# A macaron block on one core: unread TensorE matmuls issued into four waits of its queue

## The edit

A helper issues `count` matmuls of bf16 ones (128 x 128 stationary, 512 columns moving) into a PSUM bank. Every one starts its own accumulation, and nothing reads the results. Calls of it are put at waits of TensorE's queue: in the first routing and the first expert, in attention's preparation, in the last routing, and behind the last scatter ahead of the second expert stage. No other instruction changes.

```diff
+        def keep_busy(to, count):
+
+            for _ in range(count):
+                nc.tensor.matmul(to.rearrange("p (t k) -> p t k", k=P), onesb[:],
+                                 onesb[:, None, :].broadcast_to([P, 4, P]), start=True, stop=True)
...
                 table(0)
                 table(1)
+                keep_busy(bank[7], 13)
...
                     up(c, 0, q, e)
+                    if warm:
+                        keep_busy(y_bank[1], 10)
                     if first:
                         transposes(e, q, use, 1)
                     up(c + 1, 1, q, e)
...
                 pe.wait_ge(slot_ok, 1)
+                keep_busy(bank[7], 12)
                 transposes(0, 0, 0, 0)
+                keep_busy(bank[7], 3)
                 pe.wait_ge(s_cdve, 3)
-                expert(0, 0, 0, True, True)
+                expert(0, 0, 0, True, True, True)
...
-                for name in PRO[:4]:
+                pe.wait_ge(v_ones, 1)
+                keep_busy(bank[6], 12)
+                pe.wait_ge(x1_ok, 1)
+                keep_busy(bank[6], 4)
+                pe.wait_ge(f_chain, 2)
+                keep_busy(bank[6], 4)
+                norm_task(pro_at, "x_t0", 0)
+                keep_busy(bank[6], 2)
+                for name in PRO[1:4]:
                     norm_task(pro_at, name, 0)
+                keep_busy(bank[6], 6)
...
+                    if NM1 <= m < NM1 + 2:
+                        pe.wait_ge(st_evac, 4 * PAIRS)
+                        keep_busy(bank[6], 2)
+                    if m > NM1 + 3:
+                        keep_busy(bank[6], 2)
...
+                spare = ring[3 - SLOT["score", NS - 1] - SLOT["score", NS - 2]][:, 1, :]
+                WARM = {"r_rk0": 4, "o_p1": 2, "r_t1": 16, "r_lg1": 3, "r_rk1": 9}
                 for u in range(NU - LAG, NU):
                     values((NG * B - 1) % 2, NG * B - 1, u)
                     if u == NU - LAG:
+                        keep_busy(spare, 6)
                         late_task("r_t0")
                 for name in TAIL[1:]:
+                    keep_busy(spare, WARM[name] if name in WARM else 0)
...
+                pe.wait_ge(scattered[0], 16 * TOPK * T * B)
+                keep_busy(spare, 15)
```

More of the change, by code:

```diff
@@ L1202, in down, with expert @@
                     i.then_inc(dn_full, 1)
-                def expert(e, q, use, more, first=False):
+                def expert(e, q, use, more, first=False, warm=False):
                     c = NC * e
```

## What the kernel has to compute

```python
x = x + 0.5 * ffn(layernorm(x), gate_w, c_fc, fc_bias, c_proj, proj_bias)
x = x + attn(layernorm(x), wq, bq, wk, bk, wv, bv, wo, bo)
x = x + 0.5 * ffn(layernorm(x), gate_w, c_fc, fc_bias, c_proj, proj_bias)

def ffn(...):          # top 2 of 8 experts, capacity int(1.25 * n * 2 / 8) = 1280 rows each
    logits = xt @ gate_w; top_logits, top_idx = top_k(logits, 2)
    ...                # rank of each token in its expert; those past the capacity are dropped
    h = gelu(expert_batches @ c_fc + fc_bias)
    out = combine(h @ c_proj + proj_bias)
```

## The kernel as it stood

| what | value |
|---|---|
| median of 3 runs | 1020.65 us (1020.26 to 1021.42) |
| the profiled execution | 1020.99 us, its span 1019.2 us |
| mean granted TensorE clock over the span | 0.905 |
| PE busy | 820.8 us (81%) |
| DVE / ACT / POOL busy | 601.6 / 523.0 / 489.3 us |
| granted clock, 60 to 70 us / 70 to 80 us / 80 to 90 us | 0.50 / 0.76 / 1.00 |
| granted clock, 220 to 225 us / 225 to 245 us / 245 to 250 us | 0.99 / 0.50 / 0.62 |
| granted clock, 255 to 260 us / 260 to 265 us / 270 to 290 us | 0.56 / 0.76 / 0.50 |
| granted clock, 795 to 800 us / 800 to 805 us / 805 to 845 us | 1.00 / 0.68 / 0.50 |
| granted clock, 845 to 850 us / 850 to 990 us | 0.89 / 1.00 |

### Profiler output for the unedited kernel

How to read it: one execution, slowest core, us unless ns; L and a number is a source line. 1 busy time by engine, 2 the same in 40 slices (tenths; PEclk the granted TensorE clock), 3 DMA queues, 4 the chain that set the end, 5 groups by cost and what they waited for, 6 DMA issues and landing times. The chain is left out here.

```text
span 1019.2 us, 18079 instructions
## 1 busy us (share of the span) xinstructions
PE 820.8 (81%) x6599; PEld 445.0 (44%) x6599; DVE 601.6 (59%) x1237; ACT 523.0 (51%) x841; POOL 489.3 (48%) x686
## 2 busy tenths in 40 slices
PE   8469999963878888988878888888888509999990
PEld 7437877841223223332323323333232307787780
DVE  7931121223788878887778888778774423234235
ACT  6323243342347766787566877566766303433330
POOL 6047456415755552665477432662125552545453
PEclk9769999996669999999799999999999758999995
DMA  7215576531454161531533415241202124423236
GB/s 201 81 27 151 146 195 171 150 113 40 148 139 137 31 193 34 167 89 30 174 86 96 138 31 158 79 113 56 58 8 89 48 66 149 136 78 101 74 138 232
DMA packets 96186, 110.81 MB, mean 109 GB/s; under 512 B 12280, under 2 KB 68764, under 8 KB 96105
## 3 DMA queue, kind: packets, MB, share of 16 engines
q1 hardware_dynamic: 84968, 89.25, 29.9%
q0 software_dynamic: 9216, 17.98, 6.8%
q10 hardware_dynamic: 1920, 2.51, 0.7%
HBM read 57.86 MB, written 52.89 MB: 109 GB/s over the span
## 5 line engine op out<-in xcount | busy, mean ns | idle before, releaser
L1907 DVE TENSOR_REDUCE m_blk<-banks 128x8 f32<-128x1024 f32 (+1 forms) x320 | 348.3, 1114 | 63.8 <-PE banks L1511 51.7
L1828 ACT ACTIVATE pt<-banks 128x1024 f32<-128x1024 f32 (+3 forms) x384 | 300.4, 811 | 136.5 <-PE banks L1495 134.2
L1543 PE MATMUL banks<-pt,vs 128*32 128x512 f32 (+3 forms) x1536 | 171.2, 519 | 7.2 <-POOL pt L2256 3.8
L1495 PE MATMUL banks<-qb,kp 64*128 64x512 bf16 (+3 forms) x768 | 129.1, 342 | 50.1 <-DVE m_blk L1907 46.2
L2256 POOL TENSOR_SCALAR_AFFINE_SELECT pt<-pt 128x512 f32<-128x512 f32 x128 | 81.5, 637 | 176.9 <-ACT pt L1828 176.6
L1511 PE MATMUL banks<-kp,qa 64*128 64x128 bf16 (+4 forms) x1152 | 123.3, 288 | 20.8 <-ACT pt L1828 11.7
L849 POOL DMA_INDIRECT xe<-xn_rows,slot_tok x80 | 79.9, 999 | 94.2 <-PE banks L1190 37.2
L675 POOL DMA_INDIRECT y_tab<-ys,ids x70 | 68.0, 972 | 81.3 <-DVE ys L635 64.2
L1106 ACT ACTIVATE he<-banks,b_up 128x512 f32<-128x512 f32 (+1 forms) x96 | 57.9, 616 | 90.0 <-PE banks L1190 89.6
L1511 PEld LDWEIGHTS banks<-kp,qa 48*128 48x128 bf16 (+1 forms) x1152 | 45.5, 97 | 127.6 <-ACT pt L1828 87.2
L585 ACT ACTIVATE hT<-banks,bfc 128x512 f32<-128x512 f32 (+1 forms) x96 | 56.2, 615 | 84.8 <-DVE bfc L607 48.8
(11 more groups left out here) (344 smaller groups left out, 1127.5 us busy)
## 6 DMA issues: line engine op xcount, KB each, us to landing
bucket<-zero SPq DMA_DIRECT2D x16, 660.0 KB, 5.6
qb<-q_stack SPq DMA_DIRECT2D x32, 192.0 KB, 3.5
qa<-q_stack SPq DMA_DIRECT2D x30, 192.0 KB, 3.6
kp<-k_stack SPq DMA_DIRECT2D x30, 192.0 KB, 4.2
q_stack<-qp SPq DMA_DIRECT2D x18, 256.0 KB
k_stack<-kq SPq DMA_DIRECT2D x18, 256.0 KB
y_slots<-ye SPq DMA_DIRECT2D x16, 256.0 KB, 2.5
mid<-x SPq DMA_DIRECT2D x8, 512.0 KB, 3.4
```

The costliest lines, as they stand in the source:

```text
L1495: i = nc.tensor.matmul(ring[SLOT["score", 2 * u + pair]][:, s, 0:w], kp[g][rows_s, pair, kb * P:(kb + 1) * P], qb[par][rows_s, pair, q0:q0 ...
L1543: i = nc.tensor.matmul(o_bank[VW * h:VW * h + VW, q:q + w], vs[par][:, kb, h, :], pt[u % PTS][:, h, 0:w], start=u in (0, SECOND), stop=u i ...
L1828: nc.scalar.activation(pt[u % PTS][:, 2 * pair:2 * pair + 2, 0:w], ring[SLOT["score", 2 * u + pair]][:, :, 0:w], ACT.Exp, scale=SCALE).the ...
L1907: nc.vector.tensor_reduce(dst, ring[slot][:, :, 0:blocks * P].rearrange("p s (j k) -> p s j k", k=P), AX.X, ALU.max).then_inc(m_done, 1)
```

## Expected

It took TensorE's critical work behind waits, at clock 0.50, as the time to win, and VectorE's maxima as hiding gains from 265 us. Gains of 2.6, 2.5, 2.8 and 2.0 sum to 9.9 us; less 1 us: 1011.8 us, between 1007.5 and 1016.5.

## On the chip

The kernel needs nearly the same time, 0.43% less.

The changed kernel takes 1016.22 us (median of 20 runs, 1010.65 to 1019.11) against 1021.03 us of the kernel before (median of 20 runs, 1014.33 to 1025.33) on the same chips. The ratio, estimated from the runs, is 0.9957, with a 95% interval of 0.9941 to 0.9973: faster by 0.4%, 4.4 us of 1021 (the two medians lie 4.8 us apart). The forecast was 1011.8 us. The profiled execution took 1015.42 us, its span 1013.6 us, 5.6 us less than the span before.

The account below looks back on a forecast made before the run.

Parts of the forecast that it names:

- The idea: At TensorE's waits: added matmuls fit in, keep the clock at 1.00, and real matmuls behind take about half their time.
- three of the four places: First expert stage 2.6 us, last routing 2.8 us and second expert stage 2.0 us, each forecast as gained.
- The step that failed: Attention's preparation: q and k projections and transposes of both halves at full clock, counted as 2.5 us gained.
- The step as it was put: Preparation: from 265 us VectorE's maxima are nearly gapless and hide any TensorE gain, so only 2.5 us counted.
- the case in which the clock does not rise at all: Waits overfilled by 2 us in last routing, 3 before first expert, 3 among maxima: about 1027 us; slower had 0.06.
- that term: Preparation's 2.5 us: q projection from 2.07 to about 1.1 us, plus transposes, k projection and the second half's same work.
- First expert: forecast 2.6 us: First expert stage: eight up matmuls from 5.99 to 3.60 us, with the transposes ahead of them 2.6 us gained.
- Last routing: forecast 2.8 us: Last routing: output projection (2.07 us), transposes (1.09 us), logits, two earlier transpose sets and the scatter gain 2.8 us.
- Second expert stage: forecast 2.0 us: Second stage: sixteen up matmuls from 8.07 to about 7 us, transposes ahead gaining as much: 2.0 us.
- What was taken off for overfilled waits: 1 us deducted: at 0.31 us each, 16 matmuls ahead of the last transposes take 5.0 us in a 4.82 us wait.

Follow-up runs that it names:

- second profile: The changed kernel run once more without any edit, against the kernel before: 1016.09 us against 1022.21, ratio 0.9936 (0.9911 to 0.9961).

## Review

### Why the prediction was right about the clock and wrong about one of four places

The kernel became 4.4 us faster (0.4%) where 8.9 us were forecast; its median of 1016.22 us lies at the slow edge of the forecast range of 1007.5 to 1016.5. The idea was that TensorE's clock is low behind a wait, and that matmuls which nobody reads, issued into the wait, raise it for the real ones. That held in three of the four places, which gained 6.6 us of the 7.4 forecast for them. The step that failed is the fourth, attention's preparation: forecast 2.5 us faster, measured 1.45 us slower in the profile of the change and 0.98 us slower in a second profile of it. By the first profile that is 4.0 us less than was forecast for it.

**The main cause.** The preparation finds row maxima: TensorE computes blocks of scores and VectorE reduces each. In the second half of the tokens three such blocks follow the diagonal ones, and the change puts two unread matmuls behind each of the first two. VectorE was waiting for TensorE there, the granted clock was 0.50, and each pair held TensorE for 0.97 us. VectorE's three maxima, before in one row of 3.49 us, came 1.71 and 1.51 us apart, and from the first diagonal block to the first score of the sweep it took 21.28 instead of 18.88 us. With the matmuls and their wait taken out of only these two places it took 18.88 us again; with all matmuls among the maxima out and the waits left in, 19.04 us, and no part of that lay behind the waits. The low clock alone is not the cause: in a kernel with its added matmuls ahead of the second half and none among the maxima, where the clock fell as early (0.6 us behind VectorE's first maximum, 0.5 with the change), VectorE took 9.69 us from its first maximum to its unbroken run of 11, against 11.81 us with the change and 9.41 before. So these four matmuls cost 2.1 to 2.4 us.

**The step as it was put.** The forecast said that from 265 us on VectorE's maxima are nearly gapless and hide any gain of TensorE. That is true of the run of 11 maxima behind the projection of v: it takes 11.46 us with ten pairs of added matmuls among its inputs or without any. It is not true of the three maxima ahead of it. The first of them had waited 0.49 us for TensorE already in the profile before, and behind them VectorE stood idle for 0.40 us until v's projection. So VectorE was nearly gapless on average, busy for 8.8 of 10 us from 265 to 275 us, and still TensorE was the later one at both ends of these three. The forecast did name matmuls among the maxima that overfill their waits, at 3 us, but only in the case in which the clock does not rise at all. The clock rose in the other places; here it stood at 0.50 from 263.2 to 276.8 us.

**What the rest of that term was.** The first half of the preparation gained 0.95 us (7.45 to 6.50 us), and 1.4 us in the second profile of the change. The second half gained nothing: from the stacked matmuls to the diagonal maxima 16.31 us before and 16.31 after, with the projection of q at 2.07 us in both, as the clock was back at 0.50 when it began. The projection of k is not on the path there: it took 1.91 us in the first profile of the change and 1.08 us in the second, and the stretch 16.31 us in both. The forecast had booked the second half, with the k projection, too. Filling ahead of it with seven more matmuls, and one behind its transposes, brought its projections to full clock (1.13 us for q), and the stretch became 17.34 us: four of the added ones ran at the low clock ahead of the transposes, in 1.89 us, and the transposes no longer had to wait for VectorE but for them.

**First expert: forecast 2.6 us, measured 3.0.** The second up group fell from 5.99 to 3.70 us and the transposes ahead of it came earlier too. TensorE is busy from there on, and the rest of the stage kept its length (168.09 and 168.06 us), so all of it reached the next stage. A second profile of the change shows 2.3 us, with the first up group at 3.33 instead of 1.97 us: it was still partly at the low clock.

**Last routing: forecast 2.8 us, measured 1.9, and 2.2 in the second profile.** Output projection, transposes and logits all ran at full clock (2.07 to 1.16 us for the first). The nine matmuls ahead of the last ranks ran at the low clock in the first profile, took 3.71 us in a wait of 2.75 us and cost about 0.7 us of the ranks; at full clock, in the second profile, they took 2.10 us, and the ranks came 3.77 us after the logits' start in place of 4.50. GpSimd then sets the limit: ahead of its scatter of the second half it stood idle for 1.36 us before, for 0.81 us in the first profile of the change and for 0.30 us in the second, as between any two of its scatters. With that gap gone, TensorE's ranks have no wait of GpSimd left to shorten.

**Second expert stage: forecast 2.0 us, measured 1.7.** Transposes and first 16 up matmuls fell from 10.42 to 8.72 us. The 15 added matmuls took 5.97 us, in a load that lasts longer, and ended 0.47 us ahead of the first real transposes.

**What was taken off for overfilled waits: 1 us, from a cost of 0.31 us for one added matmul.** At full clock the 16 ahead of the last transposes took 3.62 us and began 0.216 us apart, and left 1.37 us of their wait; nothing was lost there. The 0.31 us came from rows in which matmuls of 128 and of 32 rows take turns, each with weights of its own, and that was the wrong row for a series of one shape. At the low clock the nine ahead of the ranks took 3.71 us, and most of them began 0.427 us apart. The Trainium skill, TensorE: Matmul & The Clock Gate, section "Wait — 56ns, not 53.3ns?", gives 426.7 ns from start to start for 512 columns with the array cold and 215.7 ns warm; the trace agrees with both.

**Is it the clock?** With the 145 matmuls kept in number and place but cut to 16 columns, the granted clock stayed at 0.50 in the last routing and the wait behind it, the first up groups behind the waits took 5.40 and 7.64 us (3.70 and 7.03 with 512 columns), and the kernel took 1023.36 us, ratio 1.0022 (0.9996 to 1.0049) to the kernel before. So in the total neither the awake queue nor the added waits give anything. In the first expert's stretch alone 1.3 of the 3.0 us came with the short ones too, and the last routing lost 1.3; whether that is their effect or the scatter of the clock is not shown.

**The sum.** By the profiles: first expert -2.99, preparation +1.45, last routing -1.92, second stage -1.70, sweep -0.31 and -0.13 for the rest, together -5.6 us, the difference of the spans. The sweep's share is within its scatter: its instructions are the same, and it took between 511.99 and 516.53 us in the eight profiles. That scatter is also why the totals decide little here. The three kernels without any matmuls among the maxima had the longest sweeps, 514.78 to 516.53 us, yet the kernel before, which has none either, had 512.74, and the one without only the two pairs 512.75; whether a gain in the preparation can be lost inside the sweep is left open by this. With the two pairs taken out the profile's stretches give 3.0, 1.0, 2.2 and 1.7 us, 7.9 us in all or a ratio of 0.992; measured was 0.9929 (0.9902 to 0.9955). That the median without the two pairs lies 2.4 us under that of the change is not shown: it lay 1.35 us under it, with overlapping intervals.

### What to carry to other kernels

Unread matmuls that hold TensorE's clock pay where TensorE waits for something that its own queue does not delay (a gather, a load, another engine's chain), and where the real work behind the wait is on the path. Price each at the low clock, here 0.43 us for 512 columns in a series and 0.49 in a pair between other matmuls, against the shortest wait at that place, since the clock may not have risen when they run. Between two instructions whose results another engine is waiting for they were a plain loss here, and a busy share over some microseconds does not tell which those are: look at that engine's idle time ahead of each one.

### What the runs showed of the hardware that was not expected

The clock fell, and stayed low, while TensorE was busy. These windows of the changed kernel (PE, PEld, DVE, ACT, POOL busy, then the granted clock, DMA share, GB/s) hold the second half of the preparation:

```profile
259.00:263.00 4.00, 4.00 (x21) 1.24 (x20) 2.63 (x5) 2.76 (x5) 3.08 (x4) 0.91 0.48 153
263.00:267.00 4.00, 3.57 (x38) 1.34 (x36) 3.82 (x4) 0.62 (x2) 2.05 (x3) 0.52 0.49 161
267.00:271.00 4.00, 3.87 (x12) 0.58 (x10) 2.86 (x4) 0.58 (x1) 2.37 (x7) 0.50 0.70 218
271.00:276.00 5.00, 4.65 (x19) 2.27 (x17) 3.31 (x4) 1.54 (x2) 3.84 (x4) 0.50 0.72 183
276.00:281.00 5.00, 5.00 (x26) 1.19 (x24) 5.00 (x5) 0.00 (x0) 1.46 (x2) 0.92 0.29 82
```

From 263 to 276 us TensorE counts as busy for 12.1 of 13 us, at a mean granted clock of 0.51; in the second profile of the change, from 262 to 275 us, for 12.5 of 13 us at 0.50. The matmuls there are mostly of 32, 48 and 64 rows, and the projection of v is f32. Whether their shape holds the clock down was not tried. The same place shows what a filled wait is worth when the clock is low anyway: nothing but its cost.

The Trainium skill, TensorE: Matmul & The Clock Gate, section "A second HAM failure mode: psum-queue depth-cycling", tells of a kernel whose clock swings between half and full since TensorE idles briefly between groups of matmuls. The trace agrees that the clock swings between the two levels in a stretch of short waits: 0.91, 0.52 and 0.92 in the first, second and last of these windows. Brief idling as the reason is not shown here, as TensorE was idle only 0.9 us of the 13.
